# Inverse transform of the attention block: two full-precision products in place of six split passes

## The chip, the cores and the metric

One core of one Trainium2 chip. The metric is device time in microseconds (us) of one execution; lower is better. The kernel before was timed in three runs: 1266.71, 1267.25 and 1269.29 us, median 1267.25 us.

## The reference

32 rows, each 128 positions by 1024 channels. Per row:

```python
x = x + autocorrelation(layernorm(x), ctx, ctx)   # Q, K, V; 8 heads, L = 128 positions
    corr = ifft(fft(q) * conj(fft(k))).real       # per channel
    w, idx = top_k(corr, 9);  w = softmax(w)      # nine delays of each channel
    out = sum_i w_i * v[min(idx_i + pos, L - 1)]
x = x + ffn(layernorm(x), A, B, Wr)               # 64 experts of rank 16, 16 chosen
    h = x @ A;  out = (h * gates) @ B * 2
```

The nine weights of a channel are put in an array w of 128 delays. The weighted sum of shifted values is then a correlation too, so it is done with transforms along the positions as well: the even and the odd part of w's transform are multiplied with those of v (complex products, by real and imaginary parts), and an inverse transform brings the sum back. All transforms are products with 128x128 matrices.

## The kernel before, in words

The work is cut in 64 **units**: row i in two halves of 512 channels (s = 0, 1), u = 2i + s. Every tile of a unit is 128 partitions by 512 channels. In one iteration i of the main loop the unit u has its key and query transformed and correlated and its delays chosen, the unit v = u - 1 has its weights transformed and multiplied with the value, the unit z = u - 2 has its inverse transform, and the FFN of row j = i - 2 runs: at s = 0 the product with A (`h_group`), at s = 1 that with B (`y_half`). The first four units and the turning of A and B into their layout are a start-up written out call by call; iterations i = 2 and 3 and the last four are peeled, the rest is a loop. The inverse transforms of units 0 and 1 lie in the start-up (`attended`, L556), those of units 2 to 63, 62 of them, in the body.

The order on each engine is that of the source; engines meet at semaphores alone.

Precision. In the body almost every product is split: each operand is written as a high and a low part in type fp32r, and `three` (L431) adds three passes, high by high, high by low, low by high. The matrices are split once, at the start (tile `split`). A plain fp32 product is one `matmul` call with fp32 operands; the start-up uses it for all its transforms, with the unsplit matrices in `whole`, a view on `act_in` (L182), which the body overwrites later. The correlation (L489, four calls of 128 columns) is plain fp32 in the body too.

The way of a unit's weighted sum through the body:

- TensorE (L630 on): `w` is turned (L637, waits for `w_ready`), at both halves `act_in` is turned for the FFN (L443, by `transposes`), then the inverse transform of unit z: waits for `ze_hi`, `ze_lo`, `zo_hi`, `zo_lo` (L651 to L654), six passes into `P_OUT[s]` (L661, L662), then the two transforms of w of unit v (`P_WE` L667, `P_WO` L674; between them the wait for `t_hi` and `t_lo`).
- ScalarE copies and swaps halves (L707, a helper for all plain copies), and makes the high parts of the two sums (L900 to L905, `product_hi` L776 in the start-up).
- VectorE multiplies real parts into `we` and `wo` (L1299, L1308). Before that it waits for `ze_lo` and `zo_lo` of the unit before (L1297, L1305), since the sums are in the same tiles. It adds `P_OUT` to the residual (L1295) after `out_mm`, makes the low parts `wt_lo` (L1276) and `t_lo` (L1282), and normalises `w` (L1122).
- GpSimd multiplies the other terms, adds the sums in place in `we` and `wo` (L1064, L1067, semaphores `ze`, `zo`), and makes the low parts `ze_lo` and `zo_lo` (L1074 to L1078, `product_lo` L983 in the start-up).
- SyncE issues the DMAs in source order (L339 to L401, then the body).

The passes that the change touches:

```python
three(P_OUT[s][:, :], const("even_inv"), pair(ze_op), True, False)                      # L661
three(P_OUT[s][:, :], const("odd_inv"), pair(zo_op), False, True).then_inc(out_mm, 1)   # L662
```

Of the kernel before, what the change touches and what calls it, by code (L numbers as in the profile page):

```python
# [31 lines left out]
L = 128  # L32
D = 1024
ROWS = 32
CH = 512
# [54 lines left out]
def build(nc: bass.Bass, x, ctx, a_rows, wr_t, b_rows, b_t, plain_c, whole_c, sign_c, out):  # L90
# [6 lines left out]
    with stack:  # L97
        def sb(name, shape, dt=fp32):
            return stack.enter_context(nc.sbuf_tensor(name, shape, dt))

        def sem(name):
            return stack.enter_context(nc.semaphore(name))
# [10 lines left out]
        def const(name):  # L113
            n = 2 * WHOLE.index(name)
            return split[:, n, :], split[:, n + 1, :]
# [12 lines left out]
        rest = sb("rest", [L, NT, L])  # L128
        w = sb("w", [L, NT, L])
        wt_op = [sb(f"wt_{p}", [L, CH], fp32r) for p in ("hi", "lo")]  # L130
        ze_op = [sb(f"ze_{p}", [L, CH], fp32r) for p in ("hi", "lo")]
        zo_op = [sb(f"zo_{p}", [L, CH], fp32r) for p in ("hi", "lo")]
        we = sb("we", [L, CH])
        we_s = sb("we_s", [L, CH])
        wo = sb("wo", [L, CH])
# [49 lines left out]
        def first_const(name):  # L185
            return whole[:, WHOLE.index(name), :]
# [49 lines left out]
        def jobs_of(m, i, s, part):  # L236
# [15 lines left out]

        zeroed = sem("zeroed")
        q_lo, c_lo, q_terms, e_terms, o_terms = (sem(n) for n in ("q_lo", "c_lo", "q_terms", "e_terms", "o_terms"))
        ze, zo, ze_lo, zo_lo = (sem(n) for n in ("ze", "zo", "ze_lo", "zo_lo"))
        ln1, ln2, rstd1, rstd2 = (sem(n) for n in ("ln1", "ln2", "rstd1", "rstd2"))

        hi_staged = sem("hi_staged")
# [2 lines left out]
        hi_vector = sem("hi_vector")  # L261
        q_out, q_hi, c_hi, wt_hi, q_swapped, ke_r_out, ke_i_out, ko_out = (
            sem(n) for n in ("q_out", "q_hi", "c_hi", "wt_hi", "q_swapped", "ke_r_out", "ke_i_out", "ko_out"))
        t_hi, we_swapped, wo_swapped, ze_hi, zo_hi, w_exp, ln_out, gate_exp = (
            sem(n) for n in ("t_hi", "we_swapped", "wo_swapped", "ze_hi", "zo_hi", "w_exp", "ln_out", "gate_exp"))

        split_ready = sem("split_ready")
        lo_staged = sem("lo_staged")
# [48 lines left out]
        def _(sp):  # L317
            def stage_in(n):
                p = freed_by(n)
                if p is not None and turned_on_chip(p):  # L320
                    sp.wait_ge(job_mm, p)
                elif p is not None:
                    sp.wait_ge(lo_staged, p + 1)
                sp.dma_start(staged(n), jobs[n][0]).then_inc(staged_in[buffer_of[n]], 16)
# [17 lines left out]
            def load_whole(n, a, b):  # L342
                sp.dma_start(whole[:, a:b, :], whole_c[:, a * L:b * L].rearrange("p (n l) -> p n l", l=L))                    .then_inc(whole_in[n], 16)
# [16 lines left out]
            stage_in(0)  # L360
            stage_in(1)
            load_whole(1, 2, 6)
            stage_in(2)
            load_c(0, 1)
            stage_in(3)
# [64 lines left out]
        def _(pe):  # L430
# [6 lines left out]
            def pair(t):  # L437
                return t[0][:, :], t[1][:, :]
# [116 lines left out]

            def attended(z, jobs_done):  # L556

                pe.wait_ge(ze, z + 1)
                pe.wait_ge(zo, z + 1)
                after(pe, lo_staged, jobs_done)  # L560
                nc.tensor.matmul(P_OUT[z][:, :], first_const("even_inv"), we[:, :], start=True, stop=False)
                nc.tensor.matmul(P_OUT[z][:, :], first_const("odd_inv"), wo[:, :], start=False, stop=True)                    .then_inc(out_mm, 1)

            def turn_staged(n, attended_done=0):

# [57 lines left out]
            def body(m, k, att, back, ffn, more):  # L623
                i = 2 * m + k
                j = i - 2
                for s in range(2):
# [21 lines left out]
                        transposes()  # L648
                    if back:

                        pe.wait_ge(ze_hi, z + 1)  # L651
                        pe.wait_ge(ze_lo, z + 1)
                        pe.wait_ge(zo_hi, z + 1)
                        pe.wait_ge(zo_lo, z + 1)  # L654
                        if s == 0:
                            after(pe, result, 2 * j)
                            if isinstance(m, int) and i == 2:
                                pe.wait_ge(lo_staged, EARLY)
                        if s == 1 and not ffn:
                            after(pe, x2, z - 1)  # L660
                        three(P_OUT[s][:, :], const("even_inv"), pair(ze_op), True, False)  # L661
                        three(P_OUT[s][:, :], const("odd_inv"), pair(zo_op), False, True).then_inc(out_mm, 1)  # L662
                    if prev:

                        pe.wait_ge(wt_hi, v + 1)
# [39 lines left out]
        def _(act):  # L705
# [67 lines left out]
                after(act, zo, v)  # L773
                swapped(wo_s, P_WO).then_inc(wo_swapped, 1)

            def product_hi(v):  # L776
                act.wait_ge(ze, v + 1)
                copy(ze_op[0][:, :], we[:, :]).then_inc(ze_hi, v + 1)
                act.wait_ge(zo, v + 1)
                copy(zo_op[0][:, :], wo[:, :]).then_inc(zo_hi, v + 1)  # L780

            def exponentials(u):
                act.wait_ge(top_step, 5 * u + 1)
                nc.scalar.mul(neg_max[:, :], top8[:, :, 0], -1.0).then_inc(max_negated, 1)
# [52 lines left out]
            stage_hi(19)  # L837
            odd_key_out(3)
            exponentials(3)
            product_hi(2)  # L840
            stage_hi(20)
            act.wait_ge(wo_mm, 3)
            act.wait_ge(split_ready, 1)
# [2 lines left out]
            def body(m, k, att, back, ffn, more):  # L846
                i = 2 * m + k
                j = i - 2
                for s in range(2):
# [44 lines left out]
                    if ffn and s == 0:  # L894
# [2 lines left out]
                        act.wait_ge(gate_negated, j + 1)  # L897
                        act.wait_ge(gates_marked, j + 1)
                        nc.scalar.activation(P_GEXP, P_SCORE, ACT.Exp, bias=g_neg[:, :]).then_inc(gate_exp, 1)
                    if prev:  # L900
                        act.wait_ge(ze, v + 1)
                        after(act, out_mm, v)
                        copy(ze_op[0][:, :], we[:, :]).then_inc(ze_hi, 1)
                        act.wait_ge(zo, v + 1)
                        copy(zo_op[0][:, :], wo[:, :]).then_inc(zo_hi, 1)  # L905
                    if att and (s == 0 or more):
                        split_c_hi(u + 1, 1 - s, i + s)
                    if att:
# [28 lines left out]
        def _(pool):  # L937
# [42 lines left out]
                pool.wait_ge(o_terms, v + 1)  # L980
                tt(wo[:, :], wo[:, :], wo_s[:, :], ALU.add).then_inc(zo, 1)

            def product_lo(v):  # L983
                pool.wait_ge(ze_hi, v + 1)
                tt(ze_op[1][:, :], we[:, :], ze_op[0][:, :].bitcast(fp32), ALU.subtract).then_inc(ze_lo, v + 1)
                pool.wait_ge(zo_hi, v + 1)
                tt(zo_op[1][:, :], wo[:, :], zo_op[0][:, :].bitcast(fp32), ALU.subtract).then_inc(zo_lo, v + 1)

            def normalize(u):
                pool.wait_ge(ln1, u // 2 + 1)  # L990
                xs = xa[:, u % 2 * CH:(u % 2 + 1) * CH]
# [43 lines left out]
            split_q_lo(4, 0)  # L1035
            sums(2)
            scale_and_shift(1, 0, mv2, rstd2, ln2)
            product_lo(2)
            pool_stage(7)
            def body(m, k, att, back, ffn, more):  # L1040
                i = 2 * m + k
                j = i - 2
                for s in range(2):
                    u = 2 * i + s
                    v = u - 1
                    prev = back if s == 0 else att
                    if s == 1 and more:
                        scale_and_shift(0, i + 1, mv1, rstd1, ln1)
                    if att:

                        pool.wait_ge(q_swapped, u + 1)
                        pool.wait_ge(ke_i_out, u + 1)
                        tt(qs[:, :], qs[:, :], ke_i[:, s, :], ALU.mult).then_inc(q_terms, 1)  # L1053
                    if prev:
                        pool.wait_ge(we_swapped, v + 1)
                        tt(we_s[:, :], we_s[:, :], ke_i[:, 1 - s, :], ALU.mult).then_inc(e_terms, 1)
                        pool.wait_ge(wo_swapped, v + 1)
                        pool.wait_ge(ko_out, v + 1)
                        tt(wo_s[:, :], wo_s[:, :], ko_i[:, :], ALU.mult).then_inc(o_terms, 1)
                    if prev:  # L1060

                        pool.wait_ge(e_real, v + 1)
                        pool.wait_ge(e_terms, v + 1)
                        tt(we[:, :], we[:, :], we_s[:, :], ALU.add).then_inc(ze, 1)  # L1064
                        pool.wait_ge(o_real, v + 1)
                        pool.wait_ge(o_terms, v + 1)
                        tt(wo[:, :], wo[:, :], wo_s[:, :], ALU.add).then_inc(zo, 1)  # L1067
                    if s == 1 and back:
                        after(pool, ln_out, i - 1)
                        scale_and_shift(1, i - 1, mv2, rstd2, ln2)  # L1070
                    if att and (s == 0 or more):
                        split_q_lo(u + 1, 1 - s)
                        split_c_lo(u + 1, 1 - s)
                    if prev:  # L1074
                        pool.wait_ge(ze_hi, v + 1)
                        tt(ze_op[1][:, :], we[:, :], ze_op[0][:, :].bitcast(fp32), ALU.subtract).then_inc(ze_lo, 1)
                        pool.wait_ge(zo_hi, v + 1)
                        tt(zo_op[1][:, :], wo[:, :], zo_op[0][:, :].bitcast(fp32), ALU.subtract).then_inc(zo_lo, 1)  # L1078

            iterations(pool, body)  # L1080

# [1 line left out]
        def _(dve):  # L1083
# [176 lines left out]
            def body(m, k, att, back, ffn, more):  # L1260
                i = 2 * m + k
                j = i - 2
                for s in range(2):
# [30 lines left out]
                        half = res[:, 1 - k, s * CH:(s + 1) * CH]  # L1294
                        tt(half, half, P_OUT[s][:, :], ALU.add).then_inc(x2, 1)  # L1295
                    if prev:
                        after(dve, ze_lo, v)  # L1297
                        dve.wait_ge(we_swapped, v + 1)
                        tt(we[:, :], P_WE[:, :], ke_r[:, 1 - s, :], ALU.mult).then_inc(e_real, 1)  # L1299
                    if att:  # L1300
# [1 line left out]
                        dve.wait_ge(q_terms, u + 1)  # L1302
                        tt(zf[:, :], P_Q[:, :], qs[:, :], ALU.add).then_inc(zc, 1)
                    if prev:
                        after(dve, zo_lo, v)  # L1305
                        dve.wait_ge(wo_swapped, v + 1)
                        dve.wait_ge(ko_out, v + 1)
                        tt(wo[:, :], P_WO[:, :], ko_r[:, :], ALU.mult).then_inc(o_real, 1)  # L1308
# [50 lines left out]
```

## Time and profile before

| | before |
|---|---|
| median of three runs | 1267.25 us |
| profiled execution, device time | 1266.65 us |
| its span | 1264.8 us |
| TensorE matmul busy | 1228.2 us (97%), 6522 instructions |
| weight loads busy | 1030.2 us (81%) |
| VectorE / ScalarE / GpSimd busy | 974.6 / 973.3 / 807.4 us |
| granted TensorE clock, mean | 0.992 |

The profiled execution's own time is 1.85 us more than its span, which is what lies around the span. Matmul durations overlap each other, since they are pipelined: what one costs is read from start to start, not from its duration. A plain fp32 matmul call is listed as two matmul records of the same line, a fp32r one as one.

### The profile page before, as it was taken

The page shows a single profiled execution, that of the slowest core. Times are in us where ns is not written, and L with a number is a line of the kernel's source. Part 1 is how long each engine was busy: PE and PEld are TensorE (multiplying, and loading weights), DVE is VectorE, ACT ScalarE, POOL GpSimd, SP SyncE. Part 2 cuts the span into 40 slices and gives each one's busy share as a digit, 9 for nine tenths or more (in the row PEclk, how much of TensorE's full clock was granted, in tenths as well). Part 3 has the DMA queues.
Part 4 walks back from the last instruction along what each step waited for, and adds up shares of the span by engine and source line. Part 5 has one row for each costly group of instructions (what it writes and reads, how often), then busy time and mean ns, then how long its engine had stood idle before and what let it go on. Part 6 is the DMA issues. An engine that isn't in the chain of part 4 may idle for free.

```text
span 1264.8 us, 24406 instructions
## 1 busy us (share of the span) xinstructions
PE 1228.2 (97%) x6522; PEld 1030.2 (81%) x6522; DVE 974.6 (77%) x3383; ACT 973.3 (77%) x1834; POOL 807.4 (64%) x783
## 2 busy tenths in 40 slices
PE   6789999999999999999999999999999999999997
PEld 3377888888888888888888888888888888888886
DVE  5888787787888787888787788778788878787732
ACT  6788877878877878877788887787887787888720
POOL 4776676676676667667667667667666666766620
PEclk9889999999999999999999999999999999999999
DMA  6422101111111111110111110111111111111000
GB/s 196 161 76 68 67 26 68 66 66 42 66 37 54 66 66 58 49 57 34 66 66 66 41 66 25 66 66 66 44 64 41 50 66 66 62 47 59 1 34 34
DMA packets 33903, 76.67 MB, mean 61 GB/s; under 512 B 4304, under 2 KB 10704, under 8 KB 33872
## 3 DMA queue, kind: packets, MB, share of 16 engines
q1 hardware_dynamic: 33872, 76.30, 17.3%
q8 instruction: 14, 0.23, 0.1%
q14 instruction: 17, 0.14, 0.0%
HBM read 59.51 MB, written 16.78 MB: 60 GB/s over the span
## 4 chain that ended last, share of the span: by engine, by line
PE 93%; DVE 2%; ACT 2%; issue 1%; DMA 0%; SPq 0%; DVEq 0%; ACTq 0%
PE bank L433 27%; PE bank L435 27%; PE bank L434 27%; PE bank L443 4%; PE bank L489 4%; PE bank L637 2%; ACT qs L707 0%; PE bank L570 0%; ACT wo_s L707 0%; DVE w L1122 0%; DVE rest L1103 0%; PE bank L551 0%; DMA act_in<-whole_c 0%; PE bank L499 0%; DVE w L1116 0%
## 5 line engine op out<-in xcount | busy, mean ns | idle before, releaser
L433 PE MATMUL bank<-aw_hi,t_hi 128*128 128x288 f32 (+1 forms) x768 | 252.4, 329 | 1.1 <-DVE t_lo L1282 1.1
L435 PE MATMUL bank<-aw_hi,t_lo 128*128 128x288 f32 (+1 forms) x768 | 252.6, 329 | 0.0
L434 PE MATMUL bank<-aw_lo,t_hi 128*128 128x288 f32 (+1 forms) x768 | 252.3, 328 | 0.0
L1053 POOL TENSOR_TENSOR qs<-qs,ke_i 128x512 f32<-128x512 f32 x60 | 77.5, 1292 | 237.6 <-ACT ke_i L881 237.6
L433 PE MATMUL bank<-bt_hi,t_hi 128*128 128x512 f32 x512 | 202.6, 396 | 1.2 <-DVE t_lo L1282 1.1
L435 PE MATMUL bank<-bt_hi,t_lo 128*128 128x512 f32 x512 | 202.6, 396 | 0.0
L434 PE MATMUL bank<-bt_lo,t_hi 128*128 128x512 f32 x512 | 202.6, 396 | 0.0
L433 PEld LDWEIGHTS bank<-aw_hi,t_hi 128*128 128x128 f32 x768 | 144.6, 188 | 14.1 <-issue 1.3
L434 PEld LDWEIGHTS bank<-aw_lo,t_hi 128*128 128x128 f32 x768 | 144.6, 188 | 12.9
L435 PEld LDWEIGHTS bank<-aw_hi,t_lo 128*128 128x128 f32 x768 | 144.6, 188 | 11.5
L707 ACT ACTIVATE ke_r<-bank 64x512 f32<-64x512 f32 x128 | 75.6, 591 | 60.1 <-PE bank L435 58.7
L433 PEld LDWEIGHTS bank<-bt_hi,t_hi 128*128 128x128 f32 x512 | 96.2, 188 | 24.9 <-ACT t_hi L707 1.3
L435 PEld LDWEIGHTS bank<-bt_hi,t_lo 128*128 128x128 f32 x512 | 96.2, 188 | 23.2
L434 PEld LDWEIGHTS bank<-bt_lo,t_hi 128*128 128x128 f32 x512 | 96.1, 188 | 23.2
L1299 DVE TENSOR_TENSOR we<-bank,ke_r 128x512 f32<-128x512 f32 x61 | 42.2, 691 | 65.7 <-ACT we_s L707 65.5
L1078 POOL TENSOR_TENSOR zo_lo<-wo,zo_hi 128x512 fp32r<-128x512 f32 x61 | 90.7, 1486 | 0.0
L944 POOL TENSOR_TENSOR c_lo<-c,c_hi 128x512 fp32r<-128x512 f32 x60 | 77.8, 1296 | 18.4 <-ACT c_hi L707 18.4
L707 ACT ACTIVATE ze_hi<-we 128x512 fp32r<-128x512 f32 x62 | 39.2, 633 | 64.2 <-POOL we L1064 64.2
L955 POOL TENSOR_SCALAR rstd<-mv 128x1 f32<-128x1 f32 x64 | 12.2, 191 | 117.5 <-DVE mv L1093 114.9
L707 ACT ACTIVATE t_hi<-bank 128x512 fp32r<-128x512 f32 x128 | 69.3, 599 | 23.0 <-PE bank L443 23.0
L914 ACT ACTIVATE bank<-bank,neg_max 128x128 f32<-128x128 f32 x240 | 66.8, 342 | 26.1 <-DVE rest L1103 25.2
L1276 DVE TENSOR_TENSOR wt_lo<-bank,wt_hi 128x512 fp32r<-128x512 f32 x61 | 42.1, 690 | 55.6 <-ACT wt_hi L707 55.6
(149 smaller groups left out, 3457.4 us busy)
## 6 DMA issues: line engine op xcount, KB each, us to landing
xa<-x SPq DMA_DIRECT2D x32, 512.0 KB, 3.2
c<-ctx SPq DMA_DIRECT2D x64, 256.0 KB, 3.5
res<-x SPq DMA_DIRECT2D x32, 512.0 KB, 3.8
out<-y SPq DMA_DIRECT2D x32, 512.0 KB, 2.9
y<-a_rows SPq DMA_DIRECT2D x11, 256.0 KB, 3.1
res<-b_t SPq DMA_DIRECT2D x8, 256.0 KB, 3.3
res<-a_rows SPq DMA_DIRECT2D x5, 256.0 KB, 3.4
y<-b_t SPq DMA_DIRECT2D x4, 256.0 KB, 2.9
```

The costliest lines, as they stand in the source:

```text
L433: nc.tensor.matmul(dst, st[0], mv_[0], start=start, stop=False)
L434: nc.tensor.matmul(dst, st[0], mv_[1], start=False, stop=False)
L435: return nc.tensor.matmul(dst, st[1], mv_[0], start=False, stop=stop)
L443: last = nc.tensor.transpose(P_T[h][:, c * L:(c + 1) * L], act_in[:, (4 * h + c) * L:(4 * h + c + 1) * L], ident)
L489: last = nc.tensor.matmul(P_CORR[:, t * L:(t + 1) * L], zf[:, t * L:(t + 1) * L], corr_inv, start=True, stop=True)
L707: return nc.scalar.activation(dst, src, ACT.Copy)
L914: last = nc.scalar.activation(P_EXP[:, t * L:(t + 1) * L], P_CORR[:, t * L:(t + 1) * L], ACT.Exp, bias=neg_max[:, t:t + 1])
L944: tt(c_op[1][:, :], c32[:, s, :], c_op[0][:, :].bitcast(fp32), ALU.subtract)\
L1053: tt(qs[:, :], qs[:, :], ke_i[:, s, :], ALU.mult).then_inc(q_terms, 1)
L1078: tt(zo_op[1][:, :], wo[:, :], zo_op[0][:, :].bitcast(fp32), ALU.subtract).then_inc(zo_lo, 1)
L1276: tt(wt_op[1][:, :], P_WT[:, :], wt_op[0][:, :].bitcast(fp32), ALU.subtract)\
L1299: tt(we[:, :], P_WE[:, :], ke_r[:, 1 - s, :], ALU.mult).then_inc(e_real, 1)
```

## The change

The sums `we` and `wo` go into the inverse transform as they are, in fp32, against the unsplit matrices, in every unit. The tiles `ze_op` and `zo_op`, the four instructions that filled them in each unit (two on ScalarE, two on GpSimd) and their semaphores are gone. The unsplit inverse matrices get a tile of their own, `inverse`, with one more DMA of 128 KB on SyncE's queue in the start-up. VectorE's writes to `we` and `wo` wait for `out_mm` of the unit before in place of `ze_lo` and `zo_lo`.

```diff
-        ze_op = [sb(f"ze_{p}", [L, CH], fp32r) for p in ("hi", "lo")]
-        zo_op = [sb(f"zo_{p}", [L, CH], fp32r) for p in ("hi", "lo")]
+        inverse = sb("inverse", [L, 2, L])
...
             load_whole(1, 2, 6)
+            sp.dma_start(inverse[:, :, :], whole_c[:, 4 * L:6 * L].rearrange("p (n l) -> p n l", l=L))\
+                .then_inc(inverse_in, 16)
             stage_in(2)
...
             def attended(z, jobs_done):
+                pe.wait_ge(inverse_in, 16)
...
-                nc.tensor.matmul(P_OUT[z][:, :], first_const("even_inv"), we[:, :], start=True, stop=False)
+                nc.tensor.matmul(P_OUT[z][:, :], inverse[:, 0, :], we[:, :], start=True, stop=False)
...
                     if back:
-                        pe.wait_ge(ze_hi, z + 1)
-                        pe.wait_ge(ze_lo, z + 1)
-                        pe.wait_ge(zo_hi, z + 1)
-                        pe.wait_ge(zo_lo, z + 1)
+                        pe.wait_ge(ze, z + 1)
+                        pe.wait_ge(zo, z + 1)
...
-                        three(P_OUT[s][:, :], const("even_inv"), pair(ze_op), True, False)
-                        three(P_OUT[s][:, :], const("odd_inv"), pair(zo_op), False, True).then_inc(out_mm, 1)
+                        nc.tensor.matmul(P_OUT[s][:, :], inverse[:, 0, :], we[:, :], start=True, stop=False)
+                        nc.tensor.matmul(P_OUT[s][:, :], inverse[:, 1, :], wo[:, :], start=False, stop=True)\
+                            .then_inc(out_mm, 1)
...
-            product_hi(2)
...
                     if prev:
-                        act.wait_ge(ze, v + 1)
-                        after(act, out_mm, v)
-                        copy(ze_op[0][:, :], we[:, :]).then_inc(ze_hi, 1)
-                        act.wait_ge(zo, v + 1)
-                        copy(zo_op[0][:, :], wo[:, :]).then_inc(zo_hi, 1)
...
-            product_lo(2)
...
-                    if prev:
-                        pool.wait_ge(ze_hi, v + 1)
-                        tt(ze_op[1][:, :], we[:, :], ze_op[0][:, :].bitcast(fp32), ALU.subtract).then_inc(ze_lo, 1)
-                        pool.wait_ge(zo_hi, v + 1)
-                        tt(zo_op[1][:, :], wo[:, :], zo_op[0][:, :].bitcast(fp32), ALU.subtract).then_inc(zo_lo, 1)
...
-                        after(dve, ze_lo, v)
+                        after(dve, out_mm, v)
...
-                        after(dve, zo_lo, v)
+                        after(dve, out_mm, v)
```

## Rows read from the trace of the kernel before

**Rows 1.** Busy time by engine in one stretch: length, each engine, TensorE clock, DMA
```profile
600.00:1166.00 566.00, 566.00 (x3048) 481.60 (x3047) 452.85 (x1578) 456.15 (x860) 379.24 (x362) 1.00 0.16 56
```

**Rows 2.** TensorE's waits between 80 and 1180 us: total, times, longest
```profile
PE bank L637 <- DVE w L1122: 0.9, 1, 0.9
PE bank L433 <- DVE t_lo L1282: 0.3, 1, 0.3
```

**Rows 3.** Costliest groups of the page: busy us, mean ns, idle before
```profile
L1078 POOL TENSOR_TENSOR zo_lo<-wo,zo_hi 128x512 fp32r<-128x512 f32 x61 | 90.7, 1486 | 0.0
L707 ACT ACTIVATE ze_hi<-we 128x512 fp32r<-128x512 f32 x62 | 39.2, 633 | 64.2 <-POOL we L1064 64.2
```

**Rows 4.** Timeline of TensorE, a unit with s = 0: start us, duration us
```profile
603.30 1.04 PE L443 MATMUL bank<-plain,act_in 128*128 128x128 f32 x8
604.10 0.48 PE L433 MATMUL bank<-ze_hi,split 128*128 128x512 f32 x1
604.41 0.39 PE L434 MATMUL bank<-ze_lo,split 128*128 128x512 f32 x1
...
605.57 0.39 PE L433 MATMUL bank<-wt_hi,split 128*128 128x512 f32 x1
...
606.33 0.47 PE L433 MATMUL bank<-wt_hi,split 128*128 128x512 f32 x1
...
607.10 0.30 PE L433 MATMUL bank<-aw_hi,t_hi 128*128 128x288 f32 x1
```

**Rows 5.** Timeline of TensorE, the next unit, s = 1
```profile
625.45 0.46 PE L433 MATMUL bank<-wt_hi,split 128*128 128x512 f32 x1
...
626.21 0.40 PE L433 MATMUL bank<-bt_hi,t_hi 128*128 128x512 f32 x1
```

**Rows 6.** Timeline of TensorE in the start-up, plain fp32 products
```profile
49.06 0.60 PE L570 MATMUL bank<-plain,y 128*128 128x128 f32 x4
49.49 1.02 PE L499 MATMUL bank<-c,act_in 128*128 128x512 f32 x2
50.35 0.60 PE L570 MATMUL bank<-plain,res 128*128 128x128 f32 x4
```

**Rows 7.** Timeline of TensorE, the correlation in plain fp32 in the body
```profile
613.47 1.05 PE L489 MATMUL bank<-plain,zf 128*128 128x128 f32 x8
614.28 0.48 PE L433 MATMUL bank<-c_hi,split 128*128 128x512 f32 x1
```

**Rows 8.** Timeline of VectorE, and of GpSimd, in the body
```profile
604.91 1.28 DVE L1282 TENSOR_TENSOR t_lo<-bank,t_hi 128x512 fp32r<-128x512 f32 x2
...
620.23 0.69 DVE L1122 TENSOR_TENSOR w<-w,w_inv 128x512 f32<-128x512 f32 x1
...
637.16 1.29 POOL L1076 TENSOR_TENSOR ze_lo<-we,ze_hi 128x512 fp32r<-128x512 f32 x1
...
637.30 1.70 DVE L1122 TENSOR_TENSOR w<-w,w_inv 128x512 f32<-128x512 f32 x1
```

**Rows 9.** Timeline of all engines at the end of the start-up
```profile
71.08 1.26 POOL L985 TENSOR_TENSOR ze_lo<-we,ze_hi 128x512 fp32r<-128x512 f32 x1
...
71.39 1.50 DVE L1122 TENSOR_TENSOR w<-w,w_inv 128x512 f32<-128x512 f32 x1
...
72.95 1.12 PE L637 MATMUL bank<-plain,w 128*128 128x128 f32 x4 [3.85 <-DVE w L1122]
...
75.42 0.78 PE L433 MATMUL bank<-ze_hi,split 128*128 128x512 f32 x1
...
77.91 0.40 PE L433 MATMUL bank<-wt_hi,split 128*128 128x512 f32 x1
```

**Rows 10.** DMA issues in the first 20 us: KB each, median us to landing
```profile
act_in<-whole_c SPq DMA_DIRECT2D x1, 128.0 KB, 3.3
```

**Rows 11.** Timeline of TensorE near the end, where GpSimd has no more work
```profile
1240.79 0.40 PE L433 MATMUL bank<-aw_hi,t_hi 128*128 128x512 f32 x1
...
1242.89 0.40 PE L433 MATMUL bank<-aw_hi,t_hi 128*128 128x512 f32 x1
```

More of the change, by code:

```diff
@@ L254, in build @@
         q_lo, c_lo, q_terms, e_terms, o_terms = (sem(n) for n in ("q_lo", "c_lo", "q_terms", "e_terms", "o_terms"))
-        ze, zo, ze_lo, zo_lo = (sem(n) for n in ("ze", "zo", "ze_lo", "zo_lo"))
+        ze, zo, inverse_in = (sem(n) for n in ("ze", "zo", "inverse_in"))
         ln1, ln2, rstd1, rstd2 = (sem(n) for n in ("ln1", "ln2", "rstd1", "rstd2"))
@@ L263, in build @@
             sem(n) for n in ("q_out", "q_hi", "c_hi", "wt_hi", "q_swapped", "ke_r_out", "ke_i_out", "ko_out"))
-        t_hi, we_swapped, wo_swapped, ze_hi, zo_hi, w_exp, ln_out, gate_exp = (
-            sem(n) for n in ("t_hi", "we_swapped", "wo_swapped", "ze_hi", "zo_hi", "w_exp", "ln_out", "gate_exp"))
+        t_hi, we_swapped, wo_swapped, w_exp, ln_out, gate_exp = (
+            sem(n) for n in ("t_hi", "we_swapped", "wo_swapped", "w_exp", "ln_out", "gate_exp"))
         split_ready = sem("split_ready")
@@ L560, in attended @@
                 after(pe, lo_staged, jobs_done)
-                nc.tensor.matmul(P_OUT[z][:, :], first_const("even_inv"), we[:, :], start=True, stop=False)
-                nc.tensor.matmul(P_OUT[z][:, :], first_const("odd_inv"), wo[:, :], start=False, stop=True)                    .then_inc(out_mm, 1)
+                nc.tensor.matmul(P_OUT[z][:, :], inverse[:, 0, :], we[:, :], start=True, stop=False)
+                nc.tensor.matmul(P_OUT[z][:, :], inverse[:, 1, :], wo[:, :], start=False, stop=True)                    .then_inc(out_mm, 1)
             def turn_staged(n, attended_done=0):
@@ L774, in weights_swapped @@
                 swapped(wo_s, P_WO).then_inc(wo_swapped, 1)
-            def product_hi(v):
-                act.wait_ge(ze, v + 1)
-                copy(ze_op[0][:, :], we[:, :]).then_inc(ze_hi, v + 1)
-                act.wait_ge(zo, v + 1)
-                copy(zo_op[0][:, :], wo[:, :]).then_inc(zo_hi, v + 1)
             def exponentials(u):
@@ L899, in body @@
                         nc.scalar.activation(P_GEXP, P_SCORE, ACT.Exp, bias=g_neg[:, :]).then_inc(gate_exp, 1)
-                    if prev:
-                        act.wait_ge(ze, v + 1)
-                        after(act, out_mm, v)
-                        copy(ze_op[0][:, :], we[:, :]).then_inc(ze_hi, 1)
-                        act.wait_ge(zo, v + 1)
-                        copy(zo_op[0][:, :], wo[:, :]).then_inc(zo_hi, 1)
                     if att and (s == 0 or more):
@@ L981, in sums @@
                 tt(wo[:, :], wo[:, :], wo_s[:, :], ALU.add).then_inc(zo, 1)
-            def product_lo(v):
-                pool.wait_ge(ze_hi, v + 1)
-                tt(ze_op[1][:, :], we[:, :], ze_op[0][:, :].bitcast(fp32), ALU.subtract).then_inc(ze_lo, v + 1)
-                pool.wait_ge(zo_hi, v + 1)
-                tt(zo_op[1][:, :], wo[:, :], zo_op[0][:, :].bitcast(fp32), ALU.subtract).then_inc(zo_lo, v + 1)
             def normalize(u):
@@ L1073, in body @@
                         split_c_lo(u + 1, 1 - s)
-                    if prev:
-                        pool.wait_ge(ze_hi, v + 1)
-                        tt(ze_op[1][:, :], we[:, :], ze_op[0][:, :].bitcast(fp32), ALU.subtract).then_inc(ze_lo, 1)
-                        pool.wait_ge(zo_hi, v + 1)
-                        tt(zo_op[1][:, :], wo[:, :], zo_op[0][:, :].bitcast(fp32), ALU.subtract).then_inc(zo_lo, 1)
             iterations(pool, body)
```

## The prediction

> **What bounds the kernel now.** I read the busy times by stretch first. Between 600 and 1166 us TensorE is busy for 566.00 of 566.00 us at a granted clock of 1.00, the full one (2.4 GHz), while GpSimd has work for 379 us and ScalarE for 456 us [rows 1]. Then its waits: in 1100 us from 80 us on, the two longest that the view lists are 0.9 us for the turning of w and 0.3 us for `t_lo` [rows 2]. So from 80 us on the end is set by the sum of TensorE's work, and an edit counts there by what it does to that sum; work taken off ScalarE, GpSimd or VectorE is worth only what TensorE waits for them. Last I read the timeline from start to start, because short waits hide inside the listed durations.
>
> **The products, in the body (62 units).** Before: the eight turnings start at 603.30, the inverse transform at 604.10, the next product (weights, even) at 605.57 [rows 4]. That is 2.27 us from the turnings to the end of the six passes; inside, five passes lie between 604.41 and 605.57, 0.232 us each, so six are 1.39 us, and the rest is the turnings with what the change of kind costs.
>
> After: the same eight turnings and two plain fp32 products of 512 columns. Such a product is in the trace only in the start-up: 0.86 us from start to start at full clock (49.49 to 50.35), and the four turnings ahead of it take 0.43 us (49.06 to 49.49) [rows 6]. Eight turnings are then 0.86 us and two products 1.72 us, 2.58 us together. **The difference is +0.31 us a unit**, 62 x 0.31 = +19.2 us.
>
> Is 0.86 us good in the body as well? The nearest row there is the correlation: four plain fp32 calls of 128 columns, eight records, 0.81 us to the next start [rows 7]; with the 0.08 us that a first pass behind such records takes more (see below), 0.89 us for 512 columns. So the low end of the price of two products is 1.62 us (+0.21 a unit, +13 us) and the high end 1.78 us plus a change of kind; I take 1.72, since the rows with 512 columns are the nearest in shape. The change of kind: the first fp32r pass after short fp32 records lasts 0.31 instead of 0.23 us (604.10 to 604.41) [rows 4]. After the change the first pass of the weights' transform follows fp32 work and may pay that 0.08 us. Its weight load could hide under a record of 0.43 us, where now it must hide under one of 0.11, so I take 0; the high end is 62 x 0.08 = 5 us. Loading the weights twice per product is in the 0.86 us.
>
> **The waits between the weights' two transforms.** The even one takes 0.76 us at s = 0 (605.57 to 606.33) and the odd one 0.77 (606.33 to 607.10) [rows 4]; at s = 1 the odd one takes 0.76 [rows 5]. Three passes at 0.233 are 0.70. The excess is 0.13 us at s = 0 and 0.06 at s = 1: the odd one waits for `t_lo`, which VectorE ends at 604.91 + 1.28 = 606.19 [rows 8]. That instruction hangs on the turnings, not on the inverse transform. When the inverse transform takes 0.31 us longer, TensorE reaches this wait 0.31 us later, and the stall, with the late weight load behind it, should vanish: 30 pairs x 0.19 = **-5.7 us**. It could also stay whole (0), if `t_lo` moved along for a reason that I don't see. More than the excess is not to be had.
>
> **The work removed from ScalarE and GpSimd.** Two copies of 0.63 us and two subtractions of some 1.3 to 1.5 us a unit [rows 3]. No step of TensorE waits for their result in rows 2, so they are worth nothing in the steady state; the cover is TensorE's own queue. In two places of the start they are worth something, because the normalising of w takes 1.50 to 1.70 us while GpSimd is in such a subtraction, against 0.69 us beside an idle GpSimd [rows 8, 9]. The one that starts at 71.39 ends TensorE's wait of 3.85 us [rows 9]: GpSimd then goes on to its last staging job instead, which may hold VectorE too, so between 0.8 us gained and 0.7 lost; I take -0.5. Once after 80 us TensorE waits 0.9 us for the same instruction [rows 2]; with the subtractions beside it gone I take -0.9, at worst 0.
>
> **The low clock.** The first inverse transform of the body runs from 75.42 to 77.91, 2.49 us [rows 9], at the low clock for most of it, since TensorE had stood still before. Four records at half speed would be 3.44 us. The clock comes back on the way, so above the +0.31 already counted I take +0.5, between 0 and 0.6.
>
> **The new DMA.** 128 KB on SyncE's queue ahead of the third staging job, at a time when the first transfers land after 3.3 us [rows 10]. The jobs behind it come later by at most the issue and its share of the transfers, under 0.9 us; part of that is lost in waits of the start-up for other things. I take +0.4 (0 to 0.9).
>
> **The changed waits.** VectorE writes `we` and `wo` after `out_mm` of the unit before instead of `ze_lo`, `zo_lo`. In its order the residual sum stands ahead, and waits for the same count of `out_mm`. So nothing new is waited for: 0. What is behind TensorE's inverse transform and comes 0.31 us later: the residual sum, the swapped copies and the layer norm; TensorE needs them several microseconds later (rows 2 show none of them late). 0.
>
> **Sum:** 19.2 - 5.7 - 0.5 - 0.9 + 0.5 + 0.4 = **+13.0 us** on the profiled execution's 1266.65 us: 1279.7. Its own time lies 0.6 us under the median of the three runs (1267.25), inside their spread; I say 1279.5.
>
> **The rivals.**
>
> *Nothing comes back (chance 0.15).* The stall at `t_lo` stays, or the first pass behind the fp32 records pays 0.08 us. Then the sum is +18 to +24, 1285 to 1291 us. For it: the cheap pass behind a long fp32 record is in no row. Against: the dates of `t_lo` in rows 4 and 8.
>
> *fp32 goes at the rate of the body's passes (0.06).* The passes in the body take 0.233 us, so 2.2 columns a nanosecond, while the fp32 records of the start-up take 0.43 for twice 512, 2.4. If fp32 in the body kept the slower rate, each product would be four of its passes: 2 x 4 x 0.233 = 1.87 us, +0.47 a unit, 29 - 6 = +23 us, 1290 us. Rows 7 speak against it (0.81 to 0.89 per 512 columns in the body). The Trainium skill, page "FP8 and Floating Point Precision", TensorE Precision Notes, has true fp32 as four passes of the array and reduced fp32 as a single one; eight against six is its verdict on this change, and by that rule the change is slower.
>
> *The passes get quicker as the others fall quiet (0.03, faster).* A pass of 512 columns takes 20 ns more than 512 columns at 2.4 GHz. If that were other engines in the way at the memories, less work for ScalarE and GpSimd could shorten all of the some 6000 other records. The point from which it decides is small: 13 us / 6000 = 2.2 ns per pass; at 4 ns the kernel ends at 1267 - 11 = 1256. Against it: near the end, where GpSimd has nothing left to do, nine passes take 2.10 us, again 0.233 each [rows 11].
>
> *The product is not full precision (0.02, faster).* If a call gave one record, two of 0.23 to 0.43 us would replace six, up to 0.9 us a unit saved, down to 1210. The start-up's calls have the same types and show two records each [rows 6].
>
> *A start that gains much (0.03, near no change).* With TensorE's whole wait of 3.85 us gone and the low clock with it, some 6 us could be had at most, which brings +13 to +7, no further; to come to no change the product would also have to cost its low end.
>
> **How the numbers follow.** My case, +13 with the bounds of its small terms, spans 1276 to 1284 and has 0.71. The range of 8 in 10 takes in the lower part of the first rival: 1275 to 1287. A measurement of this kernel can tell about 0.2%, 2.5 us, from no change. Slower 0.93, same 0.03, faster 0.04.
>
> **What would show each step.** In the profile after: two records each for two products in the inverse transform, with 1.72 us from its first start to the start of the weights' transform (1.40 or less would overturn the forecast); the even and the odd transform of the weights at 0.70 us each in both halves; a loop period for two units that grows by 0.42 us; TensorE still busy without a gap in the steady stretch; VectorE's normalising of w at 0.69 us; ScalarE and GpSimd with 124 instructions less each. If TensorE shows new waits for `we` or `wo`, or the period grows by over 0.6 us, the mechanism is another.

## The result, and the profile after

The changed kernel takes 1281.27 us (median of 4 runs, 1280.51 to 1282.30) against 1267.30 us of the kernel before in the same comparison: ratio 1.011, 95% interval 1.0095 to 1.0125, **14.0 us slower**. The profiled execution took 1282.3 us with a span of 1280.5 us, so it lies 1.0 us above its median, and the spans differ by 15.7 us.

The busy rows of the page, and the busy times by stretch (length, each engine, clock, DMA), of the kernel after:

```profile
PE 1243.8 (97%) x6398; PEld 1012.7 (79%) x6398; DVE 948.0 (74%) x3383; ACT 899.6 (70%) x1710; POOL 640.4 (50%) x659
```

```profile
600.00:1166.00 566.00, 566.00 (x2956) 467.45 (x2955) 433.87 (x1572) 414.20 (x790) 291.98 (x298) 1.00 0.17 56
```

TensorE stays busy in the whole stretch at the full clock, as in [rows 1], with fewer records in it (2956 against 3048); ScalarE, GpSimd and the weight loads have become lighter, and each of ScalarE and GpSimd has 124 instructions less over the kernel. TensorE's waits between 80 and 1190 us (total, times, longest):

```profile
PE bank L434 <- DVE t_lo L1258: 0.3, 1, 0.3
PE bank L434 <- DVE bt_lo L1140: 0.2, 1, 0.2
```

The wait of 0.9 us for w of [rows 2] is gone. TensorE has no wait for `we` or `wo`. VectorE's residual sum (L1271) waits once, 0.8 us, for the odd product (L662). The timeline of TensorE after, a unit with s = 0, and the starts of the two turnings of w that follow:

```profile
610.43 0.60 PE L639 MATMUL bank<-plain,w 128*128 128x128 f32 x4
610.87 1.04 PE L444 MATMUL bank<-plain,act_in 128*128 128x128 f32 x8
611.74 1.02 PE L661 MATMUL bank<-we,inverse 128*128 128x512 f32 x2
612.60 1.02 PE L662 MATMUL bank<-wo,inverse 128*128 128x512 f32 x2
613.06 0.79 PE L434 MATMUL bank<-wt_hi,split 128*128 128x512 f32 x1
613.69 0.39 PE L435 MATMUL bank<-wt_lo,split 128*128 128x512 f32 x1
613.92 0.39 PE L436 MATMUL bank<-wt_hi,split 128*128 128x512 f32 x1
614.15 0.40 PE L434 MATMUL bank<-wt_hi,split 128*128 128x512 f32 x1
...
614.86 0.30 PE L434 MATMUL bank<-aw_hi,t_hi 128*128 128x288 f32 x1
...
629.81 0.60 PE L639 MATMUL bank<-plain,w 128*128 128x128 f32 x4
...
648.41 0.60 PE L639 MATMUL bank<-plain,w 128*128 128x128 f32 x4
```

Two records for each product, 0.86 us from the even one to the odd one. The record at 613.06 must be read with care: it is listed while the second product still runs, and lasts 0.79 us. From 611.74 to its listed start it is only 1.32 us, which by the prediction's own sign (1.40 or less) would overturn the forecast. What counts is its successor at 613.69: one pass (0.23 us) before it is 613.46, which is 1.72 us behind 611.74. From the turnings of `act_in` to the second pass of the weights' transform it is now 2.82 us (610.87 to 613.69). Before, it was 2.27 us to the first pass [rows 4] and 0.23 more to the second, 2.50. So the products cost **+0.32 us a unit**. From the second pass of the even transform to the first pass of the FFN (613.69 to 614.86) it is 1.17 us, five passes without a gap; the three at 614.15 take 0.71 us where they took 0.77 [rows 4].

Two units (610.43 to 648.41) take 37.98 us. In the kernel before I read the turnings of w at 602.87, 622.05 and 640.39, so 37.52 us: **+0.46 us for two units**, of which 0.64 are the products and -0.18 the stall that is gone. With 30 periods of two units that is 13.8 us, about the difference in the medians; the start and the end are not in that figure. The 15.7 us between the two profiled spans divide so, by the starts of the turnings of w: 0.7 ahead of the body's first one, 1.1 in the unit behind it (low clock, see the end), 12.4 in the next 28 periods, 1.5 in the last four units. Of the 28 periods the first, where the wait for w stood, grew by 0.02 us only.

### The profile page after: what moved, and what is told of

It is laid out like the page before. It is cut to its first block, busy times and chain, and to the rows that moved or that the text cites. A ratio compares the mean times of both kernels' runs of the same rounds, so it can differ in the third digit from the quotient of the medians.

```text
span 1280.5 us, 23786 instructions
## 1 busy us (share of the span) xinstructions
PE 1243.8 (97%) x6398; PEld 1012.7 (79%) x6398; DVE 948.0 (74%) x3383; ACT 899.6 (70%) x1710; POOL 640.4 (50%) x659
## 4 chain that ended last, share of the span: by engine, by line
PE 93%; ACT 3%; DVE 2%; issue 1%; DMA 0%; SPq 0%; ACTq 0%; DVEq 0%
PE bank L434 24%; PE bank L435 24%; PE bank L436 24%; PE bank L444 4%; PE bank L490 4%; PE bank L661 4%; PE bank L662 4%; PE bank L639 2%; ACT qs L708 0%; ACT wo_s L708 0%; PE bank L572 0%; PE bank L552 0%; DVE rest L1079 0%; DMA act_in<-whole_c 0%; ACT we_s L708 0%
## 5 line engine op out<-in xcount | busy, mean ns | idle before, releaser
L708 ACT ACTIVATE c_hi<-c 128x512 fp32r<-128x512 f32 x60 | 37.9, 632 | 149.0 <-PE bank L436 149.0
L1037 POOL TENSOR_TENSOR we_s<-we_s,ke_i 128x512 f32<-128x512 f32 x61 | 79.2, 1299 | 10.7 <-ACT we_s L708 10.7
```

The costliest lines, as they stand in the source:

```text
L708: return nc.scalar.activation(dst, src, ACT.Copy)
```

## The experiments

Each profile gives the period of two units in the steady stretch to some 0.02 us, which tells terms apart that the runs' spread of about 2 us would hide. Periods are read as above, from the starts of the turnings of w; where only two are shown, they lie two units apart.

**Products alone** (the kernel before with only TensorE's part of the change, the tile `inverse` and its DMA among it; the splits are still made):

```diff
...
-                        three(P_OUT[s][:, :], const("even_inv"), pair(ze_op), True, False)
-                        three(P_OUT[s][:, :], const("odd_inv"), pair(zo_op), False, True).then_inc(out_mm, 1)
+                        nc.tensor.matmul(P_OUT[s][:, :], inverse[:, 0, :], we[:, :], start=True, stop=False)
+                        nc.tensor.matmul(P_OUT[s][:, :], inverse[:, 1, :], wo[:, :], start=False, stop=True)\
+                            .then_inc(out_mm, 1)
...
                         after(dve, ze_lo, v)
+                        after(dve, out_mm, v)
...
                         after(dve, zo_lo, v)
+                        after(dve, out_mm, v)
...
```

> The kernel before with only TensorE's part of the change: two plain fp32 products on the unsplit sums, while ScalarE and GpSimd still make the high and low parts, which nobody reads any more. My theory: in the steady stretch TensorE alone sets the time, so two units take 37.98 us as in the changed kernel (37.52 before), and the total is within 1.5 us of the changed kernel's 1281.3, rather above it. Rival (the lighter load of ScalarE and GpSimd shortens TensorE's work in the changed kernel): two units take over 38.05 us here.

Measured: 1281.82 us (1281.02 to 1282.70), ratio 1.0122 (1.0105 to 1.0139). Timeline of TensorE:

```profile
610.80 0.60 PE L642 MATMUL bank<-plain,w 128*128 128x128 f32 x4
...
630.17 0.60 PE L642 MATMUL bank<-plain,w 128*128 128x128 f32 x4
...
648.78 0.60 PE L642 MATMUL bank<-plain,w 128*128 128x128 f32 x4
```

37.98 us, as in the changed kernel. The products are the whole loss in the steady stretch, and the 248 instructions that the changed kernel saves on ScalarE and GpSimd save it no time in this stretch.

**Splits gone alone** (the changed kernel with six passes on constant matrices in place of the two products; the sums `we` and `wo` are left out of the inverse transform):

```diff
...
-                        nc.tensor.matmul(P_OUT[s][:, :], inverse[:, 0, :], we[:, :], start=True, stop=False)
-                        nc.tensor.matmul(P_OUT[s][:, :], inverse[:, 1, :], wo[:, :], start=False, stop=True)\
-                            .then_inc(out_mm, 1)
+                        fixed = [split[:, n:n + 4, :].rearrange("p n l -> p (n l)") for n in (0, 4)]
+                        three(P_OUT[s][:, :], const("even_inv"), fixed, True, False)
+                        three(P_OUT[s][:, :], const("odd_inv"), fixed, False, True).then_inc(out_mm, 1)
...
```

> The other part alone: the four split instructions of a unit are gone and the sums are waited for as in the changed kernel, but the inverse transform keeps its six fp32r passes, which read constant matrices in place of the sums (so the transform of the sums is left out). My theory: nothing in the steady stretch, 37.52 us for two units with the stall at t_lo as before; one or two us gained in the start-up where w's normalising waited beside GpSimd, so 1265 to 1267 us. Rival (passes get quicker beside quieter engines): a period under 37.4 us, total under 1263.

Measured: 1266.85 us (1265.99 to 1269.65), ratio 1.0005 (0.9995 to 1.0014). Timeline of TensorE, in the steady stretch and at the first iterations:

```profile
95.10 0.60 PE L639 MATMUL bank<-plain,w 128*128 128x128 f32 x4
...
114.84 0.66 PE L639 MATMUL bank<-plain,w 128*128 128x128 f32 x4
...
119.33 0.47 PE L434 MATMUL bank<-wt_hi,split 128*128 128x512 f32 x1 [0.26 <-DVE t_lo L1258]
...
135.06 0.60 PE L639 MATMUL bank<-plain,w 128*128 128x128 f32 x4
...
603.52 0.60 PE L639 MATMUL bank<-plain,w 128*128 128x128 f32 x4
...
641.04 0.60 PE L639 MATMUL bank<-plain,w 128*128 128x128 f32 x4
```

37.52 us: quieter engines do not quicken TensorE's passes. The time is that of the kernel before; the gain that I expected in the start is not to be seen in it. The rows at 95 to 135 say why. In the kernel before the unit that ends with the 0.9 us wait took 20.68 us, here it takes 19.74: the gain is there. The next one took 19.26 before, and takes 20.22 here: the gain is given back at once. In ScalarE's timeline of this kernel the next copies stand so:

```profile
115.45 1.19 ACT L708 ACTIVATE ke_r<-bank 64x512 f32<-64x512 f32 x2
116.67 0.60 ACT L708 ACTIVATE wt_hi<-bank 128x512 fp32r<-128x512 f32 x1
```

TensorE turns w at 114.84, and ScalarE makes the copy that follows from it at 116.67, 1.83 us later, behind two copies of the key. In the profile before the same two stand at 114.94 and 115.81, 0.87 us apart. TensorE came earlier, ScalarE's queue did not: counted from the turning one unit earlier (94.26 before, 95.10 here), the copy `wt_hi` stands at 21.55 us before and at 21.57 here. `t_lo` hangs on these copies, and TensorE waits for it at 119.33.

**Eight passes** (low by low added for both sums, from the kernel before):

```diff
...
+                        nc.tensor.matmul(P_OUT[s][:, :], const("even_inv")[1], ze_op[1][:, :], start=True, stop=False)
+                        three(P_OUT[s][:, :], const("even_inv"), pair(ze_op), False, False)
+                        nc.tensor.matmul(P_OUT[s][:, :], const("odd_inv")[1], zo_op[1][:, :], start=False, stop=False)
...
```

> The kernel before with eight passes, low by low added for both sums, which is the price that four fp32r-rate passes for each product would have. My theory of the hidden stall: 2 x 2 x 0.233 = +0.93 us for two units, less the whole 0.19 us of stall at t_lo: 38.26 us, total 1267 + 0.74 x 31 = about 1290. If the stall did not go with more work ahead of it: 38.45 us and 1296.

Measured: 1291.42 us (one run). Timeline of TensorE:

```profile
614.26 0.60 PE L637 MATMUL bank<-plain,w 128*128 128x128 f32 x4
...
633.80 0.60 PE L637 MATMUL bank<-plain,w 128*128 128x128 f32 x4
...
652.55 0.60 PE L637 MATMUL bank<-plain,w 128*128 128x128 f32 x4
```

38.29 us: +0.77 for 0.93 us of passes. At least 0.16 of the 0.19 us of stall are gone, by another way of making the inverse transform longer.

**One product** (the kernel before with the even sum split and the odd one a plain fp32 product; the tile `inverse`, its DMA and VectorE's waits for `out_mm` are added as in products alone):

```diff
...
                         three(P_OUT[s][:, :], const("even_inv"), pair(ze_op), True, False)
-                        three(P_OUT[s][:, :], const("odd_inv"), pair(zo_op), False, True).then_inc(out_mm, 1)
+                        nc.tensor.matmul(P_OUT[s][:, :], inverse[:, 1, :], wo[:, :], start=False, stop=True)\
+                            .then_inc(out_mm, 1)
...
```

> Half the dose: the even sum keeps its three passes, the odd one is one plain fp32 product; all splits are still made. The added work is 0.16 us a unit. My theory (a stall of 0.13 us at s = 0 and 0.06 at s = 1 that any 0.16 us ahead of it swallows): 37.52 + 0.32 - 0.19 = 37.65 us for two units, total +4 us, 1271. Rival (the change grows in proportion to the work added): half of 0.46, 37.75 us, total +7 us, 1274.

Measured: 1272.14 us (1271.32 to 1273.64), ratio 1.0045 (1.0028 to 1.0062). Timeline of TensorE:

```profile
606.88 0.60 PE L642 MATMUL bank<-plain,w 128*128 128x128 f32 x4
...
609.98 0.40 PE L438 MATMUL bank<-wt_lo,split 128*128 128x512 f32 x1
...
611.15 0.29 PE L437 MATMUL bank<-aw_hi,t_hi 128*128 128x288 f32 x1
...
644.57 0.60 PE L642 MATMUL bank<-plain,w 128*128 128x128 f32 x4
```

37.69 us, +0.17 for 0.32 us of work. That lies between the stall that is swallowed first (37.65) and proportion (37.75), and so does the total (5.9 us above the kernel before, against 4 and 7); neither decides alone. The timeline does: from the second pass of the weights' even transform to the FFN it is 1.17 us (609.98 to 611.15), as in the changed kernel, where the kernel before takes 1.30 at s = 0 (605.80 to 607.10) and 1.22 at s = 1. So one product already swallows the stall; 0.04 us of the period are not accounted for. Half of the change costs 0.17 us for two units and the other half 0.29.

**Inverse transform first** (the changed kernel, the block of the inverse transform moved ahead of the turnings of `act_in`; at s = 1 the wait for `gated` moves with it):

```diff
+                    if back:
+                        if ffn and s == 1:
+                            pe.wait_ge(gated, 3 * (j + 1))
+                        pe.wait_ge(ze, z + 1)
...
                     if ffn:
...
                         transposes()
-                    if back:
-                        pe.wait_ge(ze, z + 1)
...
```

> The changed kernel, with the inverse transform ahead of the turnings of act_in, so that nothing but the weights' even transform lies between the turnings and the wait for t_lo. My theory (what the longer inverse transform covers is the chain turnings, t_hi, t_lo): t_lo is ready 2.5 to 2.9 us after the turnings start, TensorE is there after 1.56, so it stalls 1.0 to 1.3 us a unit, 40.0 to 40.6 us for two units, total about 1345 to 1360. If the place of the inverse transform did not matter: 37.98 us and 1281.

Measured: 1361.87 us (one run). TensorE's timeline, and its waits between 60 and 1190 us:

```profile
607.23 1.04 PE L444 MATMUL bank<-plain,act_in 128*128 128x128 f32 x8
608.02 0.48 PE L434 MATMUL bank<-wt_hi,split 128*128 128x512 f32 x1
...
610.01 0.47 PE L434 MATMUL bank<-wt_hi,split 128*128 128x512 f32 x1 [1.04 <-DVE t_lo L1260]
```

```profile
PE bank L434 <- DVE t_lo L1260: 57.0, 55, 1.0
```

The odd transform begins 2.78 us after the turnings and not 1.6: the time from the turnings to `t_lo` is the hard one, and the inverse transform is what fills it. Two units take 40.6 us. Taking the same work from that place costs 80 us; the total lies 2 us above the range expected.

**Copies first** (the kernel before; ScalarE copies `wt_hi` and `t_hi` ahead of the real key part), in both halves, and in a second kernel at s = 0 alone (`if att and s == 0` at the new place, `s == 1` at the old one):

```diff
-                    if att:
-                        act.wait_ge(ke_mm, u + 1)
-                        after(act, e_real, u - 1)
-                        copy(ke_r[0:HALF, s, :], P_KE[0:HALF, :])
-                        copy(ke_r[HALF:L, s, :], P_KE[0:HALF, :]).then_inc(ke_r_out, 1)
                     if prev:
...
                     if ffn:
...
+                    if att:
+                        act.wait_ge(ke_mm, u + 1)
+                        after(act, e_real, u - 1)
+                        copy(ke_r[0:HALF, s, :], P_KE[0:HALF, :])
+                        copy(ke_r[HALF:L, s, :], P_KE[0:HALF, :]).then_inc(ke_r_out, 1)
```

> The kernel before, with ScalarE's two copies of the real key part moved behind its copies for wt_hi and t_hi, so that t_lo is ready earlier. My theory: the hidden stall of 0.19 us for two units hangs on ScalarE's queue ahead of t_lo and goes: 37.33 us, total 1261. Rival: the key copies come 1.2 us later at s = 1, where the sum zf was only 0.9 us early for the correlation, and TensorE waits there instead: two units at 37.5 us or more, total 1266 or more.

Measured: 1273.12 us (1272.46 to 1274.20), ratio 1.0045 (1.0029 to 1.0060). My theory of it fell. The unit with s = 0 got shorter by 0.10 us, but that with s = 1 longer by 0.27: the timelines of VectorE and TensorE,

```profile
634.29 0.68 DVE L1303 TENSOR_TENSOR zf<-bank,qs 128x512 f32<-128x512 f32 x1
...
635.02 1.16 PE L489 MATMUL bank<-plain,zf 128*128 128x128 f32 x8
```

show the correlation start at 635.02, just behind zf (634.97), where the pass ahead of it had started at 634.57 and was due to be followed at 634.80. The rival's wait is real. The stall at `t_lo` did shrink, as in my theory: from the second pass of the even transform to the FFN it is 1.22 us at s = 0 and 1.16 at s = 1 here, against 1.30 and 1.22 before; at s = 1 the correlation takes more than that back.

> The same move at s = 0 alone, where the correlation has 3 us to spare. My theory: the 0.13 us of stall at s = 0 goes, the 0.06 us at s = 1 stays: 37.39 us for two units, total 1262 to 1263. Rival (the stall belongs to the change of product kind or the wait itself, not to the date of t_lo): 37.52 us, 1266 to 1267.

Measured: 1265.28 us (median of 11, 1263.78 to 1265.76), ratio 0.9983 (0.9974 to 0.9992), a little **faster than both kernels**, by 0.1 to 0.3% than the kernel before. Timeline of TensorE:

```profile
602.12 0.60 PE L637 MATMUL bank<-plain,w 128*128 128x128 f32 x4
...
621.21 0.60 PE L637 MATMUL bank<-plain,w 128*128 128x128 f32 x4
...
639.55 0.60 PE L637 MATMUL bank<-plain,w 128*128 128x128 f32 x4
```

37.43 us, 0.09 less, all in the half where the order changed (other periods of this profile are 37.47). The mechanism was right; I had 0.13, and the total missed its range (1262 to 1263) by 2 us.

The same move in the changed kernel:

> The changed kernel with the same move of ScalarE's key copies at s = 0. In the kernel before it took 0.09 us off two units by an earlier t_lo. My theory: in the changed kernel the longer inverse transform has already covered t_lo, so an earlier one is worth nothing: 37.98 us for two units, total 1281 to 1282. Rival (the stall is still there in the changed kernel and was only mistaken for something else): 37.89 us, total under 1279.

Measured: 1280.27 us (1279.96 to 1280.91), ratio 1.0101 (1.0084 to 1.0118). Timeline of TensorE:

```profile
608.39 0.60 PE L639 MATMUL bank<-plain,w 128*128 128x128 f32 x4
...
646.37 0.60 PE L639 MATMUL bank<-plain,w 128*128 128x128 f32 x4
```

37.98 us: nothing in the steady stretch, so there was no stall left to take. The unit that gave the gain back (here that behind the turning at 114.36 us) took 19.66 us instead of 20.23, and TensorE's wait for `t_lo` in it is gone: this shows that the order of ScalarE's copies gave the gain back there. The total is 1 us under the changed kernel's, 0.7 under the range expected, and inside the spread of about 2 us; in the two profiles 1.2 us of the difference lie ahead of the body's first turning of w (72.53 against 73.68), in the start-up, whose order on ScalarE is the same in both.

**Matrices later** (the changed kernel, the added DMA behind four more staging jobs):

```diff
             load_whole(1, 2, 6)
-            sp.dma_start(inverse[:, :, :], whole_c[:, 4 * L:6 * L].rearrange("p (n l) -> p n l", l=L))\
-                .then_inc(inverse_in, 16)
             stage_in(2)
...
             stage_in(6)
+            sp.dma_start(inverse[:, :, :], whole_c[:, 4 * L:6 * L].rearrange("p (n l) -> p n l", l=L))\
+                .then_inc(inverse_in, 16)
             stage_in(7)
```

> The changed kernel, with the DMA of the inverse matrices issued four staging jobs later. My theory: the steady stretch stays at 37.98 us; the start-up, whose first turning of w began at 73.68 us in the changed kernel, begins it up to 0.5 us earlier, total 1280.5 to 1281.3. Rival (the extra DMA costs nothing, the start-up differs by the hiding of other work): no difference.

Measured: 1281.67 us (1280.98 to 1282.15), ratio 1.0115 (1.0099 to 1.0130), period 37.98 us. Its first turning of w in the body is at 72.75 us, but its total is that of the changed kernel. Over all profiles of this study that date is between 72.5 and 74.3 us without an order that one DMA explains, so what the DMA costs stays open; it is less than the spread of 2 us. Among the profiles that still make the splits, the two with the DMA are the latest (74.09 and 74.30, against 72.95 to 73.85), which would fit the forecast's +0.4 but does not show it.

## Why the prediction held, and where its terms were off

The direction and the mechanism of the steady part held, and its size nearly: 1281.3 lies in 1275 to 1287, 1.8 us above the forecast.

- *The products, +0.31 us a unit.* 0.32 in the profile after; 62 x 0.32 = 19.8 us against 19.2. The 0.86 us of the start-up's products hold in the body, and the first pass behind them pays nothing extra: the value taken at the low end (0) was the right one. The reason given for the 0.08 us was wrong, though. Eight turnings take 0.87 us to the next fp32 product (610.87 to 611.74) and a pass 0.23, together 1.10; before, turnings and first pass took 1.11 (603.30 to 604.41). So the change of kind costs 0.01 us, and the 0.31 us of that pass is a start listed early.
- *The waits between the weights' transforms, -0.19 for two units.* -0.18 in the profile after. That it is a stall that more work ahead swallows is shown by the eight passes (-0.16 with no fp32 product at all), by the one product, and by the order on ScalarE, which takes 0.09 of it in the kernel before and nothing in the changed one.
- *The work removed from ScalarE and GpSimd.* Nothing in the steady stretch, as said (37.52 and 37.98 with and without it). **The step that failed is the -0.9 us** for TensorE's one wait for w: the wait went, and the next unit took the gain back. The two units together take 39.94 us before, 39.96 with the splits gone alone and 39.96 in the changed kernel; with the products alone they take 40.22. So the removed splits gave nothing here beside six passes, and 0.26 us beside the products. I did not ask what is late next behind this wait. It was ScalarE's queue, whose copies did not come earlier. The -0.5 us at the first wait lies inside the scatter of the start, but its mechanism is in the profiles: the normalising of w that ends the wait took 1.50 to 1.52 us in the six that make the splits, and 0.85 to 0.86 in the five that don't.
- *The low clock, +0.5.* The time from the inverse transform's first start to the second pass behind it went from 2.72 us (75.42 to 78.14) to 3.69 us (76.30 to 79.99), +0.97, so 0.65 above the 0.32 already counted. This is one pair of profiles, and the products are not its whole cause: with the splits gone alone the same six passes take 3.14 us there (75.67 to 78.81), 0.42 more than before, since the passes stay at 0.43 us each for longer after the turning of w. Why is open.
- *The new DMA, +0.4.* Open, see above.
- *The changed waits, 0.* TensorE has no wait for `we` or `wo`, and VectorE's writes of them none for `out_mm`. The residual sum's single wait of 0.8 us for the odd product has no counterpart before; no wait of TensorE follows from it in the view.

So the sum of 13.0 stands against 14.0 in the medians and 15.7 in the profiled spans. Most of the 2.7 us by which the spans exceed the sum can be named: +0.9 from the products and the stall (0.32 and 0.18 in place of 0.31 and 0.19, added over the units), some +0.5 from the wait that was given back (the two units grew by 0.02 where the forecast has 0.42 - 0.9), +0.8 from the date of the body's first turning of w (0.7 later instead of 0.1 earlier), +0.2 from the low clock. That the medians come within 1 us of the sum is in part luck: the changed kernel's profiled run lies 1.0 us above its median and that of the kernel before 0.65 below its own.

The rivals: *nothing comes back* would need 38.16 us for two units; the changed kernel, the products alone and the eight passes show the stall swallowed. *fp32 at the rate of the body's passes* is refuted by 0.86 us from 611.74 to 612.60. What it would have cost is the eight-pass kernel, 1291.4 us. The Trainium skill, page "FP8 and Floating Point Precision", TensorE Precision Notes, counts four passes for true fp32. The trace agrees with that sign (dearer than three split passes), and puts the price at 0.86 / 0.233 = 3.7 of the fp32r passes that this kernel makes; that a fp32r product is a single pass is read here from its one record. *Quicker passes beside quieter engines* is refuted by the splits gone alone (37.52 us, as before). *A start that gains much* did not come: the first wait for w is 3.77 us where it was 3.85. *Not full precision* is refuted by the two records for each product.

## What to carry to other kernels

On an engine that hardly waits, count its own work first, from start to start: three split passes against one full-precision product is 0.70 against 0.86 us here, and the four helpers' instructions of the split cost nothing in the steady stretch, since their engines have time to spare. Look for stalls of a tenth of a microsecond that no wait view lists, by comparing equal groups of passes: they swallow the first part of any added work, and a cheap reorder elsewhere may remove them. Where a wait is removed, follow the next unit as well: an order fixed by another engine's queue takes the gain back.

## What the runs showed of the hardware that was not expected

At the full clock a fp32r pass of 512 columns takes 0.233 us with the other engines busy or quiet (period 37.52 us with and without the splits, and [rows 11]), while a plain fp32 product takes 0.86 us, which is four times 0.215. The full-precision product is so 8% cheaper than four passes. Nor is a record's listed start always the start of its work: behind a plain fp32 product the next pass is listed 0.4 us early and 0.79 us long, in every unit of the steady stretch.
